# Macaron block with sorted experts: quads ordered by early groups, and groups 0 and 1 combined inside the late shared steps

## What was changed

The table that puts tiles in order now has three classes for its rest: first the tiles that hold rows of groups 0 and 1, which so stand in the first 12 quads. When SyncE comes to quad 18 it waits for the first 12 quads to have returned, and loads groups 0 and 1 back, ahead of the tiles of quad 18. VectorE sums group 0 behind its loop over the quads and group 1 in the first late shared step. In the first layer the statistics, powers, normalised rows and transposes of these groups for `attn1` are also made there, so that `attn1` begins with `project_q(0)`. Groups 2 and 3 are still loaded after the last quad, into `routed.scratch`, and `attn1` combines them during its batch 0. In the second layer groups 0 and 1 are stored early.

```diff
+        BACK_QUADS = (T * TOPK * (NG - 2) // NG + NE * (ROWS - 1) + 8 * ROWS - 1) // (8 * ROWS)
+        BACK_AT = 18
...
             def vector_rest_table(self):
...
-                DV(DVE.tensor_reduce(out=column[:, 1:2], in_=tiles_of[:, 0, :], axis=AX, op=ALU.add))
...
+                DV(DVE.tensor_reduce(out=column[:, 3:5], in_=tiles_of[:, :, :], axis=AX, op=ALU.add))
+                DV(DVE.tensor_scalar(column[:, 5:6], column[:, 3:4], column[:, 2:3], 0.0, ALU.subtract, ALU.max))
+                DV(DVE.tensor_scalar(column[:, 6:7], column[:, 4:5], column[:, 2:3], column[:, 5:6], ALU.subtract, ALU.subtract))
...
+                NORM_AT, TURN_AT = (15, 16), (3, 5)
...
                 def sync_engine():
...
+                        if q == BACK_AT:
+                            for p in range(6):
+                                SP.wait_ge(*returned[p](4 * len(range(p, BACK_QUADS, 6))))
+                            load_back(0)
+                            load_back(1)
                         if q > 0 and q % 2 == 0:
                             load_rows(q)
...
+                    if self.output is not None:
+                        self.store(0)
+                        self.store(1)
                     for p in range(6):
                         SP.wait_ge(*returned[p](4 * len(range(p, QUADS, 6))))
-                    for g in range(NG):
-                        if g == 2 and self.another:
-                            SP.wait_ge(*up_done(self.steps))
-                        SP.dma_start(back[g].rearrange("p t n d -> p t (n d)"),
...
+                    SP.wait_ge(*quad(rows_mm, QUADS - 1))
+                    load_back(2)
+                    load_back(3)
 
                 def pool_engine():
                     for q in range(QUADS):
+                        if self.following and q in NORM_AT:
+                            self.following.power(NORM_AT.index(q))
                         POOL.wait_ge(*goal_ready(q + 1))
                         POOL.wait_ge(*quad(rows_out_ready, q))
...
                     for s in late:
                         self.scalar_shared(s)
+                        if self.following and s - self.now in TURN_AT:
+                            self.following.copy(TURN_AT.index(s - self.now))
...
+                    self.vector_sum(0)
+                    if self.following:
+                        self.following.statistics(0, self.combined[0])
                     weighted_y(QUADS - 1)
                     for s in late:
                         self.vector_shared(s)
                         g, e = divmod(s - self.first, SHARED)
+                        if s == self.now:
+                            self.vector_sum(1)
+                        if self.following and s == self.now + 1:
+                            self.following.statistics(1, self.combined[1])
+                            self.following.normalise(0)
+                        if self.following and s == self.now + 3:
+                            self.following.normalise(1)
...
+                        if self.following and s - self.now in TURN_AT:
+                            self.following.transposes(TURN_AT.index(s - self.now))
                         self.tensor_down(s, kept)
...
         def attn1(earlier, outer, norm, srt):
...
             def pool_engine():
-                earlier.pool_pair(1)
-                norm.power(0)
-                POOL.wait_ge(*xn_ready(norm.first + 1))
                 earlier.pool_pair(2)
-                norm.power(1)
                 earlier.pool_pair(3)
                 norm.power(2)
+                srt.norm.power(0)
                 norm.power(3)
-                srt.norm.power(0)
...
-                    if b == 0:
-                        norm.copy(1)
-                    averages(b)
+                    averages(b)
+                    if b == 0:
+                        SCL.wait_ge(*earlier.back_here[2])
...
-                earlier.vector_sum(0)
-                norm.statistics(0, earlier.combined[0])
-                earlier.vector_combine(1)
-                norm.normalise(0)
-                norm.statistics(1, earlier.combined[1])
-                earlier.vector_combine(2)
-                norm.normalise(1)
                 maximum(0, 0)
                 maximum(0, 1)
-                norm.statistics(2, earlier.combined[2])
                 scale(0, 0)
                 scale(0, 1)
-                earlier.vector_combine(3)
-                norm.statistics(3, earlier.combined[3])
-                norm.normalise(2)
+                earlier.vector_combine(2)
+                norm.statistics(2, earlier.combined[2])
                 for b in range(B):
...
                     if b == 0:
-                        norm.normalise(3)
+                        norm.normalise(2)
+                        earlier.vector_combine(3)
                     if b < LAST:
                         routed_piece(b, "normalised")
+                    if b == 0:
+                        norm.statistics(3, earlier.combined[3])
+                    elif b == 1:
+                        norm.normalise(3)
...
-                PE.wait_ge(*bias_ready(1))
-                PE.wait_ge(*earlier.last_returned)
-                keep_busy(5, bank[5])
-                PE.wait_ge(*earlier.back_here[0])
-                keep_busy(7, bank[5])
                 tables, srt.rest_of_tensor = srt.tensor_first_table(), srt.tensor_rest_table()
-                norm.transposes(0)
                 project_q(0)
```

More of the change, by code:

```diff
@@ L188, in build, with __init__ @@
         class Norm:
-            def __init__(self, first, turn=None):
-                self.first, self.turn = first, turn or range(first, first + NG)
+            def __init__(self, first, turn=None, order=None):
+                self.first, self.turn, self.order = first, turn or range(first, first + NG), order or range(first, first + NG)
             def statistics(self, g, ready):
@@ L208, in power @@
                 r = rstd[:, 4 * g:4 * g + 4]
-                POOL.wait_ge(*var_ready(self.first + g + 1))
+                POOL.wait_ge(*var_ready(self.order[g] + 1))
                 POOL.tensor_tensor(r, r, mhalf[:, 4 * g:4 * g + 4], ALU.pow).then_inc(*rstd_ready.inc)
             def normalise(self, g):
-                DVE.wait_ge(*rstd_ready(self.first + g + 1))
+                DVE.wait_ge(*rstd_ready(self.order[g] + 1))
                 if self.first:
@@ L223, in transposes @@
                 keep_busy(meanwhile, bank[6])
-                PE.wait_ge(*xn_ready(self.first + g + 1))
+                PE.wait_ge(*xn_ready(self.order[g] + 1))
                 for t in range(4):
@@ L237, in ready @@
                 return xT_ready(self.turn[g] + 1)
-        norms = [Norm(NG * n) for n in range(4)] + [Norm(16, (16, 17, 19, 21)), Norm(20, (18, 20, 22, 23))]
+        norms = [Norm(NG * n) for n in range(4)] + [Norm(16, (16, 17, 19, 21), (16, 17, 18, 20)), Norm(20, (18, 20, 22, 23), (19, 21, 22, 23))]
         x_high, x_low = sb("x_high", [P, T], F32R), sb("x_low", [P, T], F32R)
@@ L556, in vector_first_table @@
             def vector_first_table(self):
-                column, tiles_of, spread32, within, opened = self.column, self.tiles_of, self.spread32, self.within, self.opened
-                facts, taken, sums, start = self.facts, self.taken, self.sums, self.start
-                found = self.found[:, :, :, :].rearrange("p h (n v) e -> p h n v e", v=2)
+                column, tiles_of, spread32 = self.column, self.tiles_of, self.spread32
+                taken, sums, start = self.taken, self.sums, self.start
                 ps, diagonal = bank[5], self.diagonal(FIRST_PAIRS)
@@ L570, in vector_first_table @@
                 DV(DVE.tensor_copy(sums[:, :, :], ps[:, 0:4 * NE].rearrange("p (v c) -> p v c", v=2)))
-                DV(DVE.tensor_tensor(start[:, :], sums[:, 0, NE:2 * NE], sums[:, 0, 0:NE], ALU.subtract))
-                DVE.tensor_tensor(start[:, :], start[:, :], sums[:, 1, NE:2 * NE], ALU.add)
+                DV(DVE.tensor_copy(start[:, 0, :], sums[:, 0, NE:2 * NE]))
+                self.vector_facts(ps, 2)
+                for h in range(2):
+                    DVE.tensor_scalar(diagonal[:, h, 2, :], ident[:, 0:FIRST_PAIRS], float(ROWS), None, ALU.mult)
+                    for n in range(2):
+                        last = DVE.tensor_scalar(diagonal[:, h, n, :], ident[:, 0:FIRST_PAIRS], self.facts[:, h, n:n + 1], None, ALU.mult)
@@ new lines, in vector_first_table @@
+                last.then_inc(*spread_ready.inc)
+                DV(DVE.tensor_scalar(taken[:, :], sums[:, 1, :], float(FIRST_TILES), None, ALU.min))
+                DV(DVE.scalar_tensor_tensor(out=taken[:, :], in0=taken[:, :], scalar=sums[:, 1, NE:NE + 1], in1=sums[:, 0, :],
+                                            op0=ALU.subtract, op1=ALU.add))
+                DV(DVE.tensor_tensor(self.taken_row[:, :], taken[:, 0:NE], taken[:, NE:2 * NE], ALU.subtract))
+                yield
```

(110 more changed lines are left out.)

43 lines of the change are left out of this document (20 added, 23 removed).

## What the kernel has to compute

```python
x = x + 0.5 * _L0_ffn_ref(_layernorm(x), ...)   # 8 experts, dense
x = x + _L0_attn_ref(_layernorm(x), ...)        # landmark attention
x = x + 0.5 * _L0_ffn_ref(_layernorm(x), ...)
x = x + 0.5 * _L1_ffn_ref(_layernorm(x), ...)   # 32 experts, top 4, and shared experts
x = x + _L1_attn_ref(_layernorm(x), ...)        # windows of 128 rows, then out @ Wo + bo
x = x + 0.5 * _L1_ffn_ref(_layernorm(x), ...)
return x                                        # (4, 512, 128) float32
# _L1_ffn_ref, cut:
scores = softmax(flat @ router_w.T + router_bias)
topk_scores, topk_idx = top_k(scores, 4)        # divided by their sum
h = silu(einsum('nd,ehd->neh', flat, gate_w)) * einsum('nd,ehd->neh', flat, up_w)
expert_out = einsum('neh,edh->ned', h, down_w)
out = (take_along_axis(expert_out, topk_idx[:, :, None], axis=1) * topk_scores[:, :, None]).sum(axis=1)
out = out + silu(flat @ sgate_w.T) * (flat @ sup_w.T) @ sdown_w.T
```

## Where the time went without the edit

| what | value |
|---|---|
| time, median of 3 runs | 822.36 us (815.64 to 824.21) |
| time of the profiled execution, its span | 825.06 us, 823.8 us |
| busy: PE, DVE, ACT, POOL | 87%, 66%, 49%, 53% |
| scatters of results, the two layers together | 160, the first at 469.3 us, the last at 802.6 us |
| last scatter, issue to landing, by the chain of waits | 2.21 us |
| windows 560 to 570, 804 to 824 us: POOL busy; DVE busy | 7.56 us; 12.51 us |

### One profiled run, no edit

The page is one execution under the profiler, slowest core; times in us unless marked ns, Lnnn a source line. Parts: engine busy times, 40 slices in busy tenths (PEclk is TensorE's granted clock), DMA queues, the critical chain, the costliest instruction groups (busy, mean ns, idle before and its releaser), DMA issues.

```text
span 823.8 us, 19545 instructions
## 1 busy us (share of the span) xinstructions
PE 714.8 (87%) x6740; PEld 548.0 (67%) x6740; DVE 544.8 (66%) x1662; ACT 400.6 (49%) x967; POOL 440.6 (53%) x485
## 2 busy tenths in 40 slices
PE   7988998898999988899898687889899887888892
PEld 6767865665997756787777455558577664555572
DVE  6885477646886628896789554553886766555446
ACT  3755745545642645555543355652354413556520
POOL 4754660052650004737566777775317777777770
PEclk9999999879999999999999899999998998999997
DMA  8999999948004809201112544432401123444317
GB/s 230 198 211 202 205 206 199 208 95 150 4 4 82 143 2 306 79 1 47 36 46 76 145 110 109 111 90 92 152 1 53 56 73 93 106 114 109 106 56 258
DMA packets 121025, 94.00 MB, mean 114 GB/s; under 512 B 14176, under 2 KB 111840, under 8 KB 120544
## 3 DMA queue, kind: packets, MB, share of 16 engines
q1 hardware_dynamic: 104256, 70.00, 39.6%
q0 software_dynamic: 9216, 19.68, 6.6%
q10 hardware_dynamic: 7456, 3.07, 1.8%
HBM read 31.76 MB, written 57.41 MB: 108 GB/s over the span
## 4 chain that ended last, share of the span: by engine, by line
PE 42%; DVE 24%; issue 11%; POOL 8%; ACT 7%; ACTq 4%; DMA 4%; SPq 0%; DVEq 0%; POOLq 0%
PE banks L1960 6%; POOL sorted_rows L462 6%; PE banks L960 5%; PE banks L1340 3%; ACTq L855 3%; DVE hT L1249 3%; PE banks L967 2%; DMA tile<-sorted_rows 2%; DVE h L897 2%; PE banks L178 2%; PE banks L411 2%; DVE rows_x L217 2%; PE banks L413 2%; PE banks L1921 2%; PE banks L412 2%
## 5 line engine op out<-in xcount | busy, mean ns | idle before, releaser
L797 POOL DMA_INDIRECT expert_rows<-y,goal x160 | 153.3, 958 | 49.2 <-issue 43.0
L462 POOL DMA_INDIRECT sorted_rows<-rows_x,row_of x128 | 125.6, 982 | 69.5 <-issue 36.5
L1208 ACT ACTIVATE ys<-banks,wtab 128x128 f32<-128x128 f32 x256 | 73.3, 370 | 67.1 <-PE banks L1340 55.6
L960 PE MATMUL banks<-routed_w,t 128*64 x320 | 80.7, 397 | 9.4 <-issue 8.3
L411 PE MATMUL banks<-x_high,w_high 128*128 128x512 f32 x192 | 84.1, 438 | 0.4 <-POOL w_low L1087 0.4
L880 DVE COPY t<-banks 128x512 f32<-128x512 f32 x40 | 27.6, 690 | 85.9 <-PE banks L937 85.8
L1134 POOL TENSOR_TENSOR x<-ys,x 128x512 f32<-128x512 f32 x43 | 55.1, 1281 | 52.5 <-ACT ys L1208 52.2
L1340 PE MATMUL banks<-w,hT 128*128 128x128 f32 x512 | 70.5, 281 | 13.4 <-DVE hT L1249 13.2
L960 PE MATMUL banks<-routed_scratch,t 128*64 128x256 f32 x320 | 80.8, 397 | 0.0
L1340 PEld LDWEIGHTS banks<-w,hT 128*128 128x128 f32 x512 | 64.5, 193 | 22.5 <-issue 14.7
L413 PE MATMUL banks<-x_high,w_low 128*128 128x512 f32 x192 | 76.2, 397 | 0.0
(11 more groups left out here) (372 smaller groups left out, 1745.0 us busy)
## 6 DMA issues: line engine op xcount, KB each, us to landing
sorted_rows<-zeros SPq DMA_DIRECT2D x32, 1120.0 KB, 17.9
tile<-sorted_rows SPq DMA_DIRECT2D x252, 35.0 KB
routed_w<-in_ffn_w SPq DMA_DIRECT2D x8, 768.0 KB, 12.0
w<-in_ffn_w SPq DMA_DIRECT2D x20, 192.0 KB, 5.3
expert_rows<-y,goal POOLq DMA_INDIRECT x160
tile<-sorted_rows ACTq DMA_DIRECT2D x68, 35.0 KB
qS<-x_high SPq DMA_DIRECT2D x8, 256.0 KB, 6.0
sorted_rows<-rows_x,row_of POOLq DMA_INDIRECT x128, 2.3
```

The source lines that it names most:

```text
L462: POOL.indirect_dma_start(sorted_rows, bass.IndirectOffsetOnAxis(self.row_of[:, g, i:i + 1], 0), rows_x[:, 4 * g + i // TOPK, :], None).th ...
L797: POOL.indirect_dma_start(expert_rows, bass.IndirectOffsetOnAxis(goal[:, 4 * q + i:4 * q + i + 1], 0), y[q % 6][:, i * P:(i + 1) * P], Non ...
L960: last = PE.matmul(pairs(q)[ROWS * h:ROWS * h + ROWS, i, :], t[q % 2][:, rows], weights(q, i, h, slice(0, 2 * P)), start=True, stop=True)
L1208: last = SCL.mul(ys[s % 2][:, j * P:(j + 1) * P], bank[4 + s % 2][:, j * P:(j + 1) * P], wtab[:, t, e:e + 1])
```

## Measured

The kernel now needs 1.7% more time.

| kernel | median us | runs | ratio to the kernel before, 95% interval |
|---|---|---|---|
| before | 822.16 | 10 (815.64 to 826.18) | 1 |
| after | 836.57 | 10 (828.27 to 843.13) | 1.017 [1.0125, 1.0215] |

The account below looks back on a forecast made before the run. Two places were taken to set the gain: the loads at the end (-4 us) and the hand-over to attn1 (+3 us). With +2 us for quad 18's delay and +1 us for tables, the sum was +2 us: 824 us, range 813 to 832.

Parts of the forecast that it names:

- four terms: End -4 us, hand-over to attn1 +3 us, early loads delaying quad 18 +2 us, longer tables +1 us.
- GpSimd's lag: Second layer: GpSimd runs behind, hiding quad 18's delay of some 3 us; only the first layer pays, +2 us.
- The hand-over to attn1: Start of attn1: earlier projections gain nothing, as batch 1's maximum moves from 605.9 to near 609 us: +3 us.
- early start: TensorE's first projection in attn1 at about 582 us instead of 588.3 us, following the shared steps.
- GpSimd's wait: Before quad 15, from near 545.5 to near 562 us for group 0's variance; quads and powers end near 590 us.
- The early loads beside the tiles: 2 MB ahead of quad 18's tiles in their queue delay that quad some 3 us: +2 us, first layer only.
- The longer tables: The longer tables that put tiles in order add 1 us.
- The end: After the last scatter: two loads left instead of four, the last landing some 4 us earlier: -4 us.
- The strongest way to the other side: Batch 1's start not held by VectorE's late groups, 6 us of earlier projections pass through, tiles in time: about 812 us.

## Review

### Why the prediction was wrong

The forecast was no change: 824 us, 813 to 832, with 0.60 on within 1%. Measured were 836.57 us against 822.16 us, slower by 1.7%. The sign of each of its four terms was right; three were too small, one step failed, and the sum came out outside the range. The step that failed is that GpSimd's lag would hide the late tiles of the second layer: that layer's scatters took 4.4 us longer instead.

By one trace of each kernel, counted from the first scatter of results, the change cost 14.7 us where the forecast has +2: 9.0 us up to batch 1's maximum (forecast +3 and +2), 4.7 us from there to the second layer's first scatter (the tables' +1), 4.4 us to that layer's last scatter (nothing), and -3.5 us to the end (-4).

**The main cause of the outcome** is GpSimd's order. The power of group 0's variances stood ahead of the scatters of quad 15 in GpSimd's stream, while VectorE gives these variances only behind its loop over all 20 quads. In the trace GpSimd takes its instructions in the order of its stream: it stood idle for 21.92 us with quads ready to be scattered. Its last scatter in the first layer began at 593.61 us, 24.1 us later than before, so VectorE waited 8.08 us for the load of group 2, and TensorE found nothing to do from 605 to 610 us. With the two powers put ahead of quads 18 and 19, and nothing else altered, the wait was 0.78 us and the kernel took 827.14 us where the changed one takes 836.57 us: 9.4 of the 14.4 us. That kernel's ratio to the one before is 1.0019 [0.9974, 1.0064], so what is left of the loss can't be told from nothing there. The same edit was worth 9.0 us (836.61 to 827.59 us) in a changed kernel whose early loads stood behind the last tiles. The forecast had this wait in it, if too short; it made the change slow, but it is not the step that failed.

**The hand-over to attn1** was forecast at +3 us: an early start, lost again to GpSimd's wait. That wait and what follows from it came as forecast, but larger: it was sized at 16.5 us, from 545.5 to 562 us, and measured at 21.92 us, from 543.84 to 565.76 us. VectorE's sum and statistics of group 0 took 4.2 us of it, from 561.48 us on. From the last shared add to batch 1's maximum the changed kernel takes 0.4 us more than before, and 7.2 us less with the powers later. The gain of the early start was therefore real, and the place of one instruction cost all of it. The forecast had the loss end with batch 1's start. It didn't: from there to the second layer's first scatter another 4.7 us are lost in the trace. There TensorE ran at 0.50 of its clock from 610 to 620 us, behind its idle stretch, where the kernel before had 1.00. But most of the 4.7 us comes with the tables: with the tables alone the stretch is already 3.0 us longer, and with the powers later it is 2.8 us. At its end GpSimd's first scatter waits for VectorE's table, 3.05 us in the changed kernel and 1.79 us with the tables alone, where the kernel before has 0.30 us. So what the idle stretch and its clock add here is at most some 2 us.

**The early loads beside the tiles** were forecast to delay quad 18 by 3 us, hidden in the second layer by GpSimd's lag: +2 us. The step that failed is "hidden". And it was not quad 18 behind the 2 MB in SyncE's queue: it was quad 17 that waited, for 2.78 us in the first layer and 3.46 us in the second. SyncE had asked for its six tiles ahead of the 2 MB, but ScalarE asked for the other two at 535.27 and 535.92 us, just behind them, and on ScalarE's queue these moved only from 539 to 543 us. In the second layer the time between the first and the last scatter grew by 4.4 us. GpSimd's lag hid a part: behind the late tiles it still stood for 1.76 and 0.96 us where the kernel before had 0.30 us, 2.1 us together, and its scatters beside VectorE's sums (below) took another 1.3 us in all. The first layer paid once more in this trace: behind the wait the clock was 0.74 and 0.58 from 540 to 550 us, and from the transposes of quad 17 to those of quad 18 it took 6.91 us, where the kernel with the later powers, which kept 1.00 there, took 4.50 us. Putting the loads behind the tiles of quad 19 gave 836.61 us, no gain: then quad 19 waits, by 1.97 us, for ScalarE's tiles again. With the new tables and the early loads alone the kernel took 831.59 us, against 829.25 us with the tables alone; these few runs leave the size of that step open, between nothing and some 6 us, and the traces have 4.4 us.

**The longer tables** were forecast at +1 us. Alone they took 829.25 us where the kernel before took 823.02 us, ratio 1.0073 [1.0034, 1.0112]. This is the second cause. VectorE's way from the counts to the table grew from 8.0 to 9.7 us in the second layer, and GpSimd's first scatter waits 1.79 us for it, where it was 0.30 us; in the first layer it is 0.56 us against 0.30 us. That explains about 2 us. The interval reaches from 2.8 to 9.2 us; in the trace a part of the rest lies in stretches of lower granted clock (0.89 where before had 1.00 from 590 to 605 us), and where the rest of the 6.2 us comes from stays open.

**The end** was forecast at -4 us, and the trace has -3.5 us from the last scatter to the end. The number came near, by another path: the last load was expected to end the kernel, but the two loads, issued at 821.8 and 822.2 us, landed 5.6 and 7.9 us later, before VectorE came to their sums at 829.55 and 832.13 us. What ends the kernel are TensorE's late shared steps, whose last add came at 828.94 us, and then two sums and the store. How near the number came is partly luck.

**The strongest way to the other side** was named as 812 us, if batch 1 weren't held by VectorE's late groups. With the powers later it isn't held, batch 1's maximum comes 7.2 us earlier counted from the last shared add, and the time is 827.14 us: the longer tables and the late tiles take that gain.

These parts don't add to 14.4 us exactly: the runs of one kernel spread over 10 to 15 us, and the stages come from one trace each.

### What to carry to other kernels

When a small step is put into another engine's in-order stream, ask when its input is made, and put it behind all work of that engine that is ready before. Here one power of 128x4 numbers, some 3 quads too early, held 20 scatters for 22 us, and later powers were worth 9.4 us. A load put early to save time at the end runs beside something: look at which transfers are in flight there, on every queue, and not only at those behind it in its own. And price the bookkeeping of a new order (tables, counts) by a run of its own; by the medians it was 6.2 us, against 3.5 us that the end won.

### What the runs showed that was not expected

GpSimd's scatters took 0.96 us throughout the kernel before, 0.98 us at most. In every kernel with the sums beside them, some took up to 1.95 us. The timeline of the changed kernel:

```profile
566.81 1.22 DVE L1088 TENSOR_TENSOR routed_scratch<-r_home 128x1024 f32<-128x1024 f32 x1
...
567.00 1.95 POOL L823 DMA_INDIRECT expert_rows<-y,goal  x1 [0.20 <-issue]
...
812.46 1.50 POOL L823 DMA_INDIRECT expert_rows<-y,goal  x1 [0.30 <-issue]
```

VectorE's sum reads both its inputs from SBUF; the scatter that began beside it took twice its time. In the kernel before and with the tables alone, no scatter of results took over 0.98 us. With the tables and the early loads, where no sum stands beside the scatters, one took 1.14 us, beside a 0.42 us instruction of VectorE with both inputs in SBUF. The same shows between two additions, each with both inputs in SBUF, in attn1:

```profile
601.52 1.76 POOL L1080 TENSOR_TENSOR routed_scratch<-routed_scratch 128x512 f32<-128x512 f32 x1 [6.95 <-DMA routed_scratch<-expert_rows]
...
602.19 1.64 DVE L1097 TENSOR_TENSOR x<-routed_scratch,x 128x512 f32<-128x512 f32 x1
```

VectorE's addition of this size takes 0.69 us elsewhere, and 1.64 us here. The Trainium skill, page "SBUF — State Buffer", section "SBUF: two separate sides", says that VectorE and GpSimd share a pair of ports, as an exclusive lock for the whole instruction, which a VectorE instruction with two SBUF inputs takes against a GpSimd instruction that reads SBUF. The trace agrees for the additions (1.64 us) and for the start of the scatter: it took 1.95 us and ended 0.92 us behind the sum beside it. It doesn't show the lock the other way there, as VectorE's next addition of two SBUF tensors, at 568.07 us, took its 0.69 us while that scatter was still running.

The clock of TensorE is the other. In the changed kernel the granted clock was 1.00 from 600 to 605 us, 0.72 in the 5 us in which TensorE did nothing, and 0.50 (the lower level, 1.2 GHz) in the 10 us from 610 us on, while TensorE was already busy again for 5.00 of the last 5 us. A wait can be paid for again behind it. It isn't always: behind its wait of 2.15 us for quad 17's tiles the kernel with the later powers kept 1.00, where the changed kernel fell to 0.74 and 0.58 behind 2.78 us.
